# Moving the first-half query projections into the layernorm stage, and alternating the attention-output bank

## What was changed

The th = 0 halves (the core's first 512 tokens, which come from layernorm tiles 0 to 7) of all 16 heads are issued in the layernorm loop, two after each of the tiles 8 to 15. The th = 1 halves of heads 0 and 1 come ahead of attention, those of heads 2 to 15 ahead of the unit g = 0. Each half now loads its head's slab of Wq, so that each slab is loaded twice. The product with V goes to `psE` in even units and to `psF` in odd units.

```diff
--- before.py
+++ after.py
@@ -229,6 +229,8 @@
                 ev = emit_i("vector", lambda E, d=dst_own, s=src_own: E.tensor_copy(d, s), "VE")
                 psT_war[half] = ev
                 ve_grp_evac_last = ev
+                if gt == 7:
+                    ve_xnT_th0[0] = ev
                 if gt == GT - 1:
                     ve_xnT_own_last = ev
 
@@ -270,42 +272,27 @@
                 ve_v_evac[jt % 2] = emit_i("vector", lambda E, jt=jt, vps=vps: E.tensor_copy(
                     v_sb[:, jt * 128:(jt + 1) * 128], vps[:, 0:128]), "VE")
 
-        st1s = {}
-        for gt in range(GT + 1):
-            if gt >= 1:
-                ln_s2(st1s[gt - 1])
-            if gt < GT:
-                st1s[gt] = ln_s1(gt)
-            if gt >= 1:
-                ln_s3(gt - 1)
-                if (gt - 1) % 4 == 3:
-                    ln_kv((gt - 1) // 4)
-
-        ac_norm_final = ac_norm_done
-
-        wait("vector", "LYI", cnt["LYI"])
-        ve_after_yinit = 0
-        for tt in range(NT):
-            ysl = y_sb[:, tt * 2048:(tt + 1) * 2048]
-            ve_after_yinit = emit_i("vector", lambda E, ysl=ysl: E.tensor_add(
-                ysl, ysl, misc[:, 0:2048]), "VE")
-
         wq_sb = [pool[:, P_WQ + i * 2048: P_WQ + (i + 1) * 2048] for i in range(2)]
         pe_wq_done = {}
+        pe_wq_buf_last = {0: 0, 1: 0}
         ve_q_evac = {}
-        ve_qf_evac = [0]
-        q_first = [True]
-
-        def q_half(ec, th):
+        psF_war = [("VE", 0)]
+        ve_xnT_th0 = [0]
+        q1_first = [True]
+
+        def q_proj_half(ec, th):
+            lws = "LWQ0" if ec % 2 == 0 else "LWQ1"
+            wait("gpsimd", "PE", pe_wq_buf_last[ec % 2])
+            lw = emit_i("gpsimd", lambda E, ec=ec: E.dma_start(
+                out=wq_sb[ec % 2], in_=wq_d[ec]), lws, 16)
+            wait("tensor", lws, lw)
             if th == 0:
-                wait("gpsimd", "PE", pe_wq_done.get(ec - 2, 0))
-                lw = emit_i("gpsimd", lambda E, ec=ec: E.dma_start(
-                    out=wq_sb[ec % 2], in_=wq_d[ec]), "LWQ0" if ec % 2 == 0 else "LWQ1", 16)
-                wait("tensor", "LWQ0" if ec % 2 == 0 else "LWQ1", lw)
-            if q_first[0]:
+                wait("tensor", "VE", ve_xnT_th0[0])
+            elif q1_first[0]:
                 wait("tensor", "VE", ve_xnT_own_last)
-                q_first[0] = False
-            wait("tensor", "VE", ve_qf_evac[0])
+                q1_first[0] = False
+            weng, wv = psF_war[0]
+            wait("tensor", weng, wv)
             last = None
             for dc in range(DC):
                 def f(E, ec=ec, th=th, dc=dc):
@@ -318,15 +305,36 @@
                 else:
                     last = emit_i("tensor", f, "PE")
             pe_wq_done[ec] = last
+            pe_wq_buf_last[ec % 2] = last
             wait("vector", "PE", last + LAG)
-            ve_qf_evac[0] = emit_i("vector", lambda E, ec=ec, th=th: E.tensor_scalar_mul(
+            ve = emit_i("vector", lambda E, ec=ec, th=th: E.tensor_scalar_mul(
                 qT[:, ec * 1024 + th * 512: ec * 1024 + (th + 1) * 512],
                 psF[:, :], QK_SCALE), "VE")
-            ve_q_evac[ec] = ve_qf_evac[0]
-
-        def q_slab(ec):
-            q_half(ec, 0)
-            q_half(ec, 1)
+            psF_war[0] = ("VE", ve)
+            ve_q_evac[ec] = ve
+
+        st1s = {}
+        for gt in range(GT + 1):
+            if gt >= 1:
+                ln_s2(st1s[gt - 1])
+            if gt < GT:
+                st1s[gt] = ln_s1(gt)
+            if gt >= 1:
+                ln_s3(gt - 1)
+                if (gt - 1) % 4 == 3:
+                    ln_kv((gt - 1) // 4)
+            if gt >= 9:
+                q_proj_half(2 * (gt - 9), 0)
+                q_proj_half(2 * (gt - 9) + 1, 0)
+
+        ac_norm_final = ac_norm_done
+
+        wait("vector", "LYI", cnt["LYI"])
+        ve_after_yinit = 0
+        for tt in range(NT):
+            ysl = y_sb[:, tt * 2048:(tt + 1) * 2048]
+            ve_after_yinit = emit_i("vector", lambda E, ysl=ysl: E.tensor_add(
+                ysl, ysl, misc[:, 0:2048]), "VE")
 
         probsT = pool[:, P_PT:P_PT + 4096]
 
@@ -339,8 +347,8 @@
         sc_war = {0: ("VE", 0), 1: ("VE", 0), 2: ("VE", 0), 3: ("VE", 0)}
         cidx = 0
         pstW = {0: ("VE", psT_war[0]), 1: ("VE", psT_war[1])}
-        av_banks = [psE, psE]
-        av_war = {"w": ("VE", max(ve_v_evac.values()))}
+        av_banks = {0: psE, 1: psF}
+        av_war0 = [("VE", max(ve_v_evac.values()))]
 
         pe_trans_slot = {}
         ve_avevac_last = 0
@@ -448,7 +456,6 @@
             nonlocal ve_avevac_last, ac_avevac_last
             u, h, g, njt = info["u"], info["h"], info["g"], info["njt"]
             ve_evac_u = 0
-            ac_evac_u = 0
             for par in range(2):
                 slot, ve_scale = info["deps"][par]
                 wait("tensor", "VE", ve_scale)
@@ -483,11 +490,11 @@
                     ev = emit_i("vector", lambda E, d=dst, s=srcp: E.tensor_copy(d, s), "VE")
                     ve_evac_u = ev
                     pstW[bank] = ("VE", ev)
-            avp = psE
-            weng, wv = av_war["w"]
+            bank_i = u % 2
+            avp = av_banks[bank_i]
+            weng, wv = av_war0[0] if bank_i == 0 else psF_war[0]
             wait("tensor", weng, wv)
             wait("tensor", "VE", ve_evac_u)
-            wait("tensor", "AC", ac_evac_u)
             last = None
             for jt in range(njt):
                 def f(E, jt=jt, avp=avp, njt=njt):
@@ -502,19 +509,19 @@
             wait("scalar", "PE", last + LAG)
             ac_avevac_last = emit_i("scalar", lambda E, h=h, g=g, avp=avp: E.copy(
                 qT[:, h * 1024 + g * 256: h * 1024 + (g + 1) * 256], avp[:, 0:256]), "AC")
-            av_war["w"] = ("AC", ac_avevac_last)
+            if bank_i == 0:
+                av_war0[0] = ("AC", ac_avevac_last)
+            else:
+                psF_war[0] = ("AC", ac_avevac_last)
 
         PIPE_LAG = 3
-        q_slab(0)
-        q_slab(1)
+        q_proj_half(0, 1)
+        q_proj_half(1, 1)
         infos = []
         units = [(h, g) for h in range(H) for g in range(4)]
         for u, (h, g) in enumerate(units):
-            if h + 2 < H:
-                if g == 0:
-                    q_half(h + 2, 0)
-                elif g == 2:
-                    q_half(h + 2, 1)
+            if h + 2 < H and g == 0:
+                q_proj_half(h + 2, 1)
             if u >= PIPE_LAG:
                 stageB(infos[u - PIPE_LAG])
             infos.append(stageA1(u, h, g))
```

## The computation

```python
B, T, EMB_DIM, NUM_HEADS, HEAD_DIM, HID = 4, 2048, 2048, 16, 128, 8192
xn = _layernorm(x, axis=-1)                      # no gain, no bias
q = (xn @ Wq).reshape(B, T, 16, 128)             # 16 query heads
k = xn @ Wk;  v = xn @ Wv                        # one key head, one value head
scores = einsum('bihd,bjd->bhij', q, k) / sqrt(128)
attn = softmax(where(j <= i, scores, -inf))      # causal
out = einsum('bhij,bjd->bihd', attn, v).reshape(B, T, 2048) @ Wo + bo
gated = silu(xn @ w_gate.T) * (xn @ w_up.T)
y = x + out + gated @ w_down.T
```

## Where the time went without the edit

| | |
|---|---|
| time, median of 3 runs | 2361.37 us (2361.05 to 2365.05) |
| profiled execution, its own time | 2361.62 us |
| span of its cores | 2351.6 to 2360.1 us |
| PE busy over the span | 1971.3 us (84%) |
| DVE busy | 842.8 us (36%) |
| ACT busy | 362.7 us (15%) |
| PE, DVE, ACT busy from 120 to 180 us (layernorm) | 24.07, 38.16, 33.52 of 60 us |
| PE, DVE, ACT busy from 420 to 520 us (attention) | 71.79, 45.98, 30.52 of 100 us |
| granted clock in the same two stretches | 0.59 and 0.83 |

### One profiled run, no edit

The page is one execution under the profiler, slowest core; times in us unless marked ns, Lnnn a source line. Parts: engine busy times, 40 slices in busy tenths (PEclk is TensorE's granted clock), DMA queues, the critical chain, the costliest instruction groups (busy, mean ns, idle before and its releaser), DMA issues.

```text
span 2360.1 us, 26391 instructions; the slowest of 8 cores (2351.6 to 2360.1 us)
## 1 busy us (share of the span) xinstructions
PE 1971.3 (84%) x10113; PEld 944.8 (40%) x10113; DVE 842.8 (36%) x1468; ACT 362.7 (15%) x578; POOL 38.5 (2%) x77
## 2 busy tenths in 40 slices
PE   1436776776767669999999999999999999999998
PEld 0323343443434434444444444444444444444443
DVE  3564444444444522131331331332232243134033
ACT  3350323233333310000000000000000000000000
POOL 0000000000000000000000000000000000000000
PEclk9758888888889779999999999999999999999999
DMA  9331101010100045441642552462363363264263
GB/s 275 104 107 18 19 10 19 10 19 10 19 10 1 1 72 88 92 72 36 107 76 41 99 89 41 85 107 37 71 107 49 59 107 65 43 107 72 37 106 143
DMA packets 15192, 155.07 MB, mean 66 GB/s; under 512 B 1824, under 2 KB 1824, under 8 KB 4192
## 3 DMA queue, kind: packets, MB, share of 16 engines
q0 software_dynamic: 10176, 118.76, 28.8%
q1 hardware_dynamic: 3600, 25.20, 3.0%
q10 hardware_dynamic: 1296, 9.44, 1.2%
HBM read 263.49 MB, written 8.39 MB: 115 GB/s over the span
## 4 chain that ended last, share of the span: by engine, by line
PE 78%; DVE 9%; issue 6%; DMA 3%; ACT 3%; DVEq 0%; ACTq 0%; SPq 0%; POOLq 0%
PE scores L623 19%; PE scores L634 19%; PE scores L670 9%; PE psF L312 5%; PE psE L670 5%; PE scores L556 5%; PE psF L670 5%; PE psE L494 4%; PE scores L380 3%; DVE pool L483 3%; DMA xtS<-x 3%; ACT pool L414 2%; PE scores L390 1%; PE psT L467 1%; DVE stats L398 1%
## 5 line engine op out<-in xcount | busy, mean ns | idle before, releaser
L623 PE MATMUL scores<-xnT,pool 128*128 128x512 bf16 x2048 | 462.9, 379 | 27.3 <-DVE y_sb L685 26.4
L634 PE MATMUL scores<-xnT,pool 128*128 128x512 bf16 x2048 | 462.9, 379 | 0.0
L650 DVE TENSOR_TENSOR qT<-qT,scores 128x512 bf16<-128x512 bf16 x128 | 88.0, 688 | 817.3 <-PE scores L634 817.3
L623 PEld LDWEIGHTS scores<-xnT,pool 128*128 128x128 bf16 x2048 | 199.1, 98 | 272.7 <-issue 34.7
L634 PEld LDWEIGHTS scores<-xnT,pool 128*128 128x128 bf16 x2048 | 200.3, 98 | 241.7
L644 ACT ACTIVATE qT<-scores 128x512 bf16<-128x512 f32 x128 | 76.4, 597 | 1262.2 <-PE scores L623 1262.2
L670 PE MATMUL scores<-pool,qT 128*128 128x512 bf16 x1024 | 241.9, 379 | 0.0
L670 PE MATMUL psE<-pool,qT 128*128 128x512 bf16 x512 | 194.0, 379 | 17.6 <-DVE qT L650 17.3
L414 ACT ACTIVATE pool<-scores,stats 128x512 bf16<-128x512 f32 (+2 forms) x144 | 173.4, 1206 | 166.7 <-DVE stats L398 80.3
L670 PE MATMUL psF<-pool,qT 128*128 128x512 bf16 x512 | 194.1, 379 | 0.0
L685 DVE TENSOR_TENSOR y_sb<-y_sb,scores 128x512 f32<-128x512 f32 x256 | 164.5, 684 | 55.8 <-PE scores L670 55.6
(11 more groups left out here) (58 smaller groups left out, 987.1 us busy)
## 6 DMA issues: line engine op xcount, KB each, us to landing
pool<-wg_l POOLq DMA_DIRECT2D x16, 2048.0 KB, 16.6
pool<-wu_l POOLq DMA_DIRECT2D x16, 2048.0 KB, 27.6
pool<-wd_l POOLq DMA_DIRECT2D x16, 2048.0 KB, 14.9
xtS<-x SPq DMA_DIRECT2D x16, 1024.0 KB, 6.0
y_sb<-x_own ACTq DMA_DIRECT2D x8, 1024.0 KB, 42.4
pool<-wq_l POOLq DMA_DIRECT2D x16, 512.0 KB, 5.0
pool<-wo_l POOLq DMA_DIRECT2D x4, 2048.0 KB, 16.4
y<-y_sb SPq DMA_DIRECT2D x8, 1024.0 KB, 4.0
```

The lines of the kernel that those rows point to most:

```text
L623: return E.matmul(gb[:, :], wg_sb[:, dc * 512 + hq * 128: dc * 512 + (hq + 1) * 128], xnT[:, dc * 1024 + th * 512: dc * 1024 + (th + 1) * ...
L634: return E.matmul(ub[:, :], wu_sb[:, dc * 512 + hq * 128: dc * 512 + (hq + 1) * 128], xnT[:, dc * 1024 + th * 512: dc * 1024 + (th + 1) * ...
```

## On the chip

The kernel now needs 0.56% more time.

The changed kernel takes 2376.26 us, median of 9 runs, where the kernel before takes 2362.11 us (10 runs of the same sitting): ratio 1.0056, 95% interval 1.0044 to 1.0068. By the ratio it is slower by about 13 us. The medians in this text are of all executions; some executions of all these kernels are disturbed and take several per cent longer, and the ratios, their intervals and the comparisons between kernels leave those out.

What follows compares the result with a forecast made beforehand. PE was taken to set the end, held up by latencies more than its own columns. +55 (layernorm stage) - 9 (ahead of attention) - 55 (inside it) = -9 us gave 2353 us, range 2338 to 2373 in 8 cases of 10.

Steps and rivals of the forecast that it cites:

- +55 against -64: Layernorm tiles 8 to 15 gain 55 us; removed halves give back 9 us ahead of attention and 55 us inside it.
- The halves do not fill the wait for the normalize: Layernorm stage: next tile's statistics stand behind the second half's eviction on VectorE, so PE still waits about 4.0 us.
- A tile at 13.2 us, the stage +55: Layernorm tiles 8 to 15: plain tile 13.2 us, +6.3; K/V tile about +8.5; two groups add 55 us.
- its strongest argument for a slower kernel (2372 us): 4 us waits halve the clock, 1 to 2 us per tile, plus exposed waits in attention: 2372 us; slower 0.31 overall.
- Two halves ahead of attention, -9: Ahead of attention: removing two halves saves 2 x (3.63 + 0.84) = 9 us.
- Fourteen halves out of attention, -55: Inside attention: 14 halves removed, counted at 3.9 us each, save 55 us.
- The newly exposed waits that the forecast named as a risk: Attention: half a microsecond of newly exposed waits in each of 14 removals, part of the 2372 us case.
- The second bank does nothing: Attention: the second output bank removes no wait, since PE waited there for VectorE's copies; no size.
- The doubled slab loads lie off the path: Loading each slab of Wq twice was claimed to lie off the path; no time counted.

## Afterwards

### Why the prediction of a gain was wrong

**The main cause.** The changed kernel is slower by 13 us because tiles 8 to 15 of the layernorm stage, which took in 16 query halves (a half is 16 matmuls: 512 tokens of one head), became 66.8 us longer (75.1 to 141.9 us), while all that the halves left behind, ahead of attention and in it, gave back 8.7 + 45.9 = 54.6 us. The forecast, 2353 us, had +55 against -64. Where it put the waits was right; two of its three sizes were off, one by 12 and one by 9 us, and both to the same side.

**The halves do not fill the wait for the normalize: right.** The forecast said that VectorE, which runs in program order, comes to the next tile's statistics only after the second half's eviction, and that PE then waits about 4.0 us. The trace has 3.98 us. With nothing changed but the order, so that the halves stand behind the statistics and ahead of the transposes, the stage took 118.4 us instead of 141.9 and the kernel 2346.6 us, 0.9932 of the time before. The order is worth 30 us, more than the whole loss.

**A tile at 13.2 us, the stage +55: the step that failed first.** It priced the transposes at 1.1 us and each half at 3.63 us, that is at the full clock of 2.4 GHz. Plain tiles took 14.6 to 16.0 us. The granted clock was 1.00 over a second half and 0.50 (1.2 GHz) behind the wait that follows it: in seven of the eight tiles the 16 transposes took 1.8 to 2.14 us, and the first half began slowly too. With 16 useless matmuls in the wait a plain tile took 147.23 - 133.50 = 13.7 us, the stage 133.8 us (+58.7, near the forecast), and the kernel 2361.6 us. So some 8 of the missing 12 us of this term are the clock's; most of the other 4 is the 0.5 us by which such a tile is still over 13.2, for PE also waits 0.52 us for the second part of the normalize between the two groups of transposes. The forecast knew the effect, as its strongest argument for a slower kernel (2372 us), but priced every tile like one with fast transposes, and the trace before had just one of these among tiles 8 to 15. The row that follows, of the kernel before, stands behind a K/V step and the same wait of 3.58 us as that one, and was slow like the six others:

```profile
119.31 2.14 PE L212 MATMUL psT<-id_sb,pool 128*128 128x128 bf16 x16 [3.58 <-ACT pool L190]
```

The Trainium skill, TensorE: Matmul & The Clock Gate, Part 1, says that "the default state is throttled, and activity releases the throttle". The traces of the filled wait agree: 0.61 us for eight transposes behind useless matmuls, 0.83 to 1.07 us behind an idle of 3.97 to 4.13 us.

**Two halves ahead of attention, -9: right.** From the first bias addition to the first scores 37.4 us became 28.7.

**Fourteen halves out of attention, -55: the second step that failed.** It took a half's length in the trace before, 3.9 us, as what its removal gives. The length was right: the halves in the place that became empty, ahead of the units g = 2, had taken 3.8 us on average, and PE's time for halves in attention fell from 117.3 us (27 halves) to 64.9 (13), by 52.4. The step from this length to the gain was not: attention became only 45.9 us shorter, 3.3 us for each half. PE's other work in attention took 326.3 us instead of 322.1, at a granted clock of 0.82 instead of 0.84, and its idle time 191.6 instead of 189.3, though part of this is that 31 of its 2577 matmul records are missing. The newly exposed waits that the forecast named as a risk are not there: for the copies of the probabilities and for the exponentials PE waited 189.3 us before and 189.6 after. The 13 halves that stayed, all ahead of g = 0, took 5.0 us each, but those in this place had taken 4.9 before.

How much the clock can hide was shown by computing those 14 halves again, in their old place: the kernel took only some 24 us more than the changed one, for attention then took 601 us at a clock of 0.89, not the 628.7 us at 0.84 of the kernel before, and on a core with all records PE's other work took 306 us instead of 326. In the kernel before, a half ahead of g = 0 took 5.15 to 5.3 us and a head 41 us until 616 us into the execution, then 3.62 and 37.3; with the halves put back it was 3.62 and 37.6 nearly from the start. The price of a half in this stage is thus not one number: (628.7 - 582.8) / 14 = 3.3 us against the slower attention, (601.0 - 582.8) / 14 = 1.3 us against the faster one. That a head with one half takes 37.4 us in the changed kernel and a head with two 37.6 with the halves put back says the same.

**The second bank does nothing: right.** With the product with V back in one bank the kernel took 2376.1 us, as the changed one; with the alternating banks alone the kernel before stayed at 1.0004 of its time.

**The doubled slab loads lie off the path: right for this kernel.** In tiles 8 to 15 PE never waited for a slab. Ahead of attention it did once, for 2.39 us, and then waited 11.5 us for VectorE's bias additions, where it had waited 14.3 us before. The loads are hidden only while the stage is slow: with the halves ahead of the transposes seven waits of the stage, 15.8 us, ended as a slab landed.

**What stays open.** What chooses between the slower and the faster pattern in attention was not found. It is not the bank, nor the kernel alone, since cores of one execution differ. The kernels with the halves put back differ from the one before in two more things that no run took apart: attention is entered from another stage, and each half loads its slab (27 loads in attention instead of 12), one of which held PE up for 5.3 us some 9 us behind the first scores.

### What to carry to other kernels

Work that is moved into a stage with idle time only fills that time if it stands, in every engine's order and not only in its own, between the instruction that starts the latency and the one that ends it: here the eviction of the moved work stood ahead of the chain that PE was waiting for. Price moved matmuls at the clock that the stage will have with them in it, and look whether a wait of some 4 us is left between them. Dense matmuls that are taken out of a stage with many small waits can return less than their length: here 3.8 us of matmuls returned 3.3 us, because the rest of the stage ran at a lower granted clock.

### What the hardware showed that was not expected

The same program on two cores of one execution, entering attention 0.1 us apart, took 627.2 us at a granted clock of 0.84 and 604.0 us at 0.88. Attention has waits of 1.1 to 1.9 us on average, 3.5 us at most, all along, and in it a head took either about 41 or about 37.5 us with the same matmuls; an execution can stay in the slower pattern for ten heads and then change. A comparison of single cores in such a stage can be off by 20 us through this alone, which is more than the effect of this change. The time of the slowest core is steadier: it lay between 2359.7 and 2365.1 us for the kernel before in the sitting of the result, but between 2392.2 and 2405.2 us for the kernel with the 14 halves put back.
